# A mixture-of-experts block on one core: 14 shared tiles ahead of the routed experts and 7 behind them, where it was 15 and 6

**Profile.** How to read it: one execution, slowest core, us unless ns; L and a number is a source line. 1 busy time by engine, 2 the same in 40 slices (tenths; PEclk the granted TensorE clock), 3 DMA queues, 4 the chain that set the end, 5 groups by cost and what they waited for, 6 DMA issues and landing times.

```text
span 1774.9 us, 44532 instructions
## 1 busy us (share of the span) xinstructions
PE 1631.4 (92%) x16177; PEld 1352.0 (76%) x16241; DVE 1341.3 (76%) x2657; ACT 827.7 (47%) x1628; POOL 705.7 (40%) x622
## 2 busy tenths in 40 slices
PE   3469997999999999879999999999999999999997
PEld 2347675666667667658888888899999999999886
DVE  2559997999998998779988877555555555555786
ACT  3135553555555554445643766444444444444442
POOL 1177766666676677533205873000000000000576
PEclk9779998999999999979999999999999999999999
DMA  8051020010001000032354765111111111111465
GB/s 219 25 142 47 22 70 20 17 62 34 21 21 40 20 20 21 20 117 91 119 175 134 253 216 169 67 49 51 47 47 47 47 47 47 47 48 53 138 206 178
DMA packets 101207, 142.56 MB, mean 80 GB/s; under 512 B 9720, under 2 KB 87880, under 8 KB 100680
## 3 DMA queue, kind: packets, MB, share of 16 engines
q1 hardware_dynamic: 92392, 118.87, 21.1%
q0 software_dynamic: 7872, 21.51, 3.7%
q10 hardware_dynamic: 832, 0.64, 0.1%
HBM read 87.62 MB, written 53.36 MB: 79 GB/s over the span
## 4 chain that ended last, share of the span: by engine, by line
PE 42%; DVE 9%; issue 3%; POOL 2%; DMA 1%; ACT 0%; POOLq 0%; DVEq 0%; SPq 0%; ACTq 0%
PE f_ps L1414 7%; PE f_ps L1415 7%; PE f_ps L1416 7%; PE f_y L1426 7%; PE f_y L1428 7%; PE f_y L1427 7%; POOL f_arena L1923 2%; DVE f_hl L1601 2%; PE f_t L1375 1%; DVE top_r L1044 1%; DVE f_hh L1599 1%; DVE wr L1690 1%; DVE wr L1110 0%; DMA out_dram<-f_arena 0%; DVE wr L1697 0%
## 5 line engine op out<-in xcount | busy, mean ns | idle before, releaser
L751 POOL TENSOR_TENSOR wr<-wr,head_of 128x1312 f16<-128x1312 f16 x130 | 305.5, 2369 | 125.6 <-DVE wr L818 118.3
L1509 ACT ACTIVATE f_hf<-f_ps,b1T_r,scale_r 128x256 f32<-128x256 f32 x384 | 195.7, 559 | 303.9 <-PE f_ps L1416 303.9
L1923 POOL DMA_INDIRECT f_arena<-y_rows,slot x82 | 85.6, 1044 | 599.5 <-DMA y_rows<-f_out 570.6
L1509 ACT ACTIVATE f_hf<-f_ps,b1T_s,scale_s 128x256 f32<-128x256 f32 (+1 forms) x336 | 168.9, 555 | 210.8 <-PE f_ps L1416 148.4
L1414 PE MATMUL f_ps<-f_xh,wr 128*128 128x256 f16 x768 | 209.4, 273 | 0.2 <-issue 0.2
L1428 PE MATMUL f_y<-wr,f_hl 128*128 x768 | 209.3, 273 | 0.0
L1415 PE MATMUL f_ps<-f_xl,wr 128*128 128x256 f16 x768 | 209.3, 273 | 0.0
L1427 PE MATMUL f_y<-wr,f_hh 128*128 x768 | 209.3, 273 | 0.0
L1416 PE MATMUL f_ps<-f_xh,wr 128*128 128x256 f16 x768 | 209.3, 273 | 0.0
L1426 PE MATMUL f_y<-wr,f_hh 128*128 x768 | 209.3, 273 | 0.0
L1414 PE MATMUL f_ps<-f_xh,w1s 128*128 128x256 f16 (+1 forms) x672 | 181.7, 273 | 5.2 <-DVE f_xl L1592 5.0
(11 more groups left out here) (304 smaller groups left out, 3769.6 us busy)
## 6 DMA issues: line engine op xcount, KB each, us to landing
f_arena<-in_L_ffn_W_r_dram SPq DMA_DIRECT2D x64, 512.0 KB, 5.1
slot_rows<-wr SPq DMA_DIRECT2D x16, 784.0 KB, 3.7
f_rows<-slot_rows SPq DMA_DIRECT2D x48, 256.0 KB, 2.7
y_rows<-f_out SPq DMA_DIRECT2D x48, 256.0 KB, 2.2
wr<-in_L_ffn_W_s_dram SPq DMA_DIRECT2D x16, 512.0 KB, 4.5
wr<-in_txt_dram SPq DMA_DIRECT2D x2, 2048.0 KB, 14.1
part_rows<-f_out SPq DMA_DIRECT2D x15, 256.0 KB, 2.2
f_arena<-part_rows SPq DMA_DIRECT2D x15, 256.0 KB, 3.9
```

The costliest lines, as they stand in the source:

```text
L751: last = g.tensor_tensor(kbd[q][:, part], qk[q][:, 1, part].unsqueeze(1).to_broadcast([P, HG, SEQ]), head_of[:].unsqueeze(2).to_broadcast( ...
L1509: last = act.activation(hf[p % 2][:, j2, 0:cols], pair[p][:, j2, 0:cols], ACT.Gelu, bias=bias_of(2 * p + j2), scale=scale[:, 1:2])
L1923: g.indirect_dma_start(y[q][:, b], None, T["y"][:, :], bass.IndirectOffsetOnAxis(ap=T["slot"][:, which, t:t + 1], axis=0), bounds_check=NT ...
```

**Old kernel.**

| what | value |
|---|---|
| median of 3 runs | 1778.1 us |
| profiled execution: its own time / its span | 1776.77 us / 1774.9 us |
| TensorE matmul busy | 1631.4 us (92%) |
| VectorE / ScalarE / GpSimd busy | 1341.3 us (76%) / 827.7 us (47%) / 705.7 us (40%) |
| TensorE idle before the last tile's second product, until VectorE's add in that tile | 4.0 us, once |
| TensorE idle before the first sorted rows are turned, until their DMA | 1.4 us, once |
| scatter of tokens (L1907), 82 DMAs, issue to landing | median 3.7 us, from 965.4 us on |
| gather of routed results (L1923), 82 DMAs | 85.6 us busy, from 1653.4 us on |

**Reference program.**

```python
h_s = _experts_mlp(u, g_shared, W1_s, b1_s, W2_s, b2_s).sum(axis=-2)      # 2 shared experts, every token
scores = jax.nn.sigmoid(u @ centroids)
gpk, i_topk = jax.lax.top_k(scores, K)                                    # K = 2 of 8 routed experts
gk = gpk / scores.sum(axis=-1, keepdims=True)
routed_all = _experts_mlp(u, g_routed, W1_r, b1_r, W2_r, b2_r)
routed_topk = jnp.take_along_axis(routed_all, i_topk[..., None], axis=2)
h_r = (gk[..., None] * routed_topk).sum(axis=-2)
return u + h_s + h_r
```

**Modification.** The first stage has 14 shared tiles (0 to 13) and the last one 7. The weights of the 8 experts are split in six tiles, 8 to 13: experts 0; 1 and 2; 3 and 4; 5; 6; 7. Before it was seven tiles, 8 to 14: 0; 1 and 2; 3; 4; 5; 6; 7. The wait for the last group of scatters so stands in tile 13 and no more in tile 14, and the load of the first sorted rows as well. In ITEMS the seven late groups are spread anew, and the last one is the short group of 128 tokens. The loops over t on three engines are unrolled.

```diff
-EARLY = 15
+EARLY = 14
...
-    TWICE = SPLIT + 1
-    assert EARLY == 2 * EXPERTS - 1 and NT % 2 == 0
+    SPLITS = {SPLIT: (0,), SPLIT + 1: (1, 2), SPLIT + 2: (3, 4), SPLIT + 3: (5,), SPLIT + 4: (6,), SPLIT + 5: (7,)}
+    assert list(SPLITS) == list(range(SPLIT, EARLY)) and NT % 2 == 0
...
-    ITEMS = [EARLY, 0, 1, EARLY + 1, 2, 3, 4, EARLY + 2, 5, 6, EARLY + 3, 7, 8, 9, EARLY + 4, 10, 11, 12, EARLY + 5, 13, 14]
+    ITEMS = [EARLY, 0, 1, EARLY + 1, 2, 3, 4, EARLY + 2, 5, 6, EARLY + 3, 7, 8, 9, EARLY + 4, 10, 11, EARLY + 5, 12, 13, EARLY + 6]
...
                 tile(SPLIT)
-                R.load(sp, 1, True)
-                tile(TWICE)
-                R.load(sp, 2, True)
-                with sp.Fori(TWICE + 1, EARLY - 1) as t:
-                    R.load(sp, t - SPLIT + 1, True)
+                for t in range(SPLIT + 1, EARLY):
+                    R.load(sp, SPLITS[t][0], True)
                     tile(t)
+                    for e in SPLITS[t][1:]:
+                        R.load(sp, e, True)
                 t = EARLY - 1
-                R.load(sp, t - SPLIT + 1, True)
-                tile(t)
...
+                def splits(t):
+                    def parts(u):
+                        es = SPLITS[t]
...
+                        if u == 0 and es[0] >= EXPERTS - len(SENT):
+                            lo, hi = SENT[es[0] - (EXPERTS - len(SENT))]
+                            act.wait_ge(scattered[es[0] - (EXPERTS - len(SENT))], 32 * (hi - lo))
...
+                        if len(es) == 1:
+                            high(es[0])(u)
+                        else:
+                            high(es[u])(None)
+                    return parts
+                for t in range(SPLIT, EARLY):
+                    shared_tile(t, SHARED * t, splits(t))
...
-                shared_tile(SPLIT, SHARED * SPLIT, low(0))
-                shared_tile(TWICE, SHARED * TWICE, lambda u: low(1 + u)(None))
-                with dve.Fori(TWICE + 1, EARLY) as t:
-                    shared_tile(t, SHARED * t, low(t - SPLIT + 1))
+                for t in range(SPLIT, EARLY):
+                    es = SPLITS[t]
+                    shared_tile(t, SHARED * t, low(es[0]) if len(es) == 1 else lambda u: low(es[u])(None))
...
-                for k in AFTER[SHARED * LATE]:
+                for k in AFTER.get(SHARED * LATE, ()):
                     add(k)
```

More of the change, by code:

```diff
@@ L1125, in experts @@
     SPLIT = EXPERTS
-    TWICE = SPLIT + 1
-    assert EARLY == 2 * EXPERTS - 1 and NT % 2 == 0
+    SPLITS = {SPLIT: (0,), SPLIT + 1: (1, 2), SPLIT + 2: (3, 4), SPLIT + 3: (5,), SPLIT + 4: (6,), SPLIT + 5: (7,)}
+    assert list(SPLITS) == list(range(SPLIT, EARLY)) and NT % 2 == 0
     LAST_BLOCKS = TT - BLK * (GROUPS - 1)
-    ITEMS = [EARLY, 0, 1, EARLY + 1, 2, 3, 4, EARLY + 2, 5, 6, EARLY + 3, 7, 8, 9, EARLY + 4, 10, 11, 12, EARLY + 5, 13, 14]
+    ITEMS = [EARLY, 0, 1, EARLY + 1, 2, 3, 4, EARLY + 2, 5, 6, EARLY + 3, 7, 8, 9, EARLY + 4, 10, 11, EARLY + 5, 12, 13, EARLY + 6]
     AFTER = {2: (0, 1), 3: (2, 3), 4: (4, 5), 5: (6, 7), 6: (8, 9), 7: (10, 11), 8: (12, 13), 9: (14, 15), 10: (16, 17), 11: (18, 19), 12: (20,)}
-    assert sorted(ITEMS) == list(range(GROUPS)) and LATE == 6
+    assert sorted(ITEMS) == list(range(GROUPS)) and LATE == 7
     late = lambda k: ITEMS[k] >= EARLY
@@ L1562, in _ @@
                     shared_tile(t, SHARED * t, routing(t))
[L1563 to L1582, removed]
+                def splits(t):
+                    def parts(u):
+                        es = SPLITS[t]
+                        if u == 0 and es[0] == 0:
+                            act.wait_ge(S["y_ready"], DIRECT)
+                        if u == 0 and es[0] == 1:
+                            act.wait_ge(S["base_stored"], 16 * (PAIRS - FIRST_PAIR_OUT))
+                        if u == 0 and es[0] == 3:
+                            act.wait_ge(S["slots_done"], 1)
+                            act.wait_ge(S["gates_done"], 1)
+                        if u == 0 and es[0] >= EXPERTS - len(SENT):
+                            lo, hi = SENT[es[0] - (EXPERTS - len(SENT))]
+                            act.wait_ge(scattered[es[0] - (EXPERTS - len(SENT))], 32 * (hi - lo))
+                        if u == 0 and es[0] == EXPERTS - len(SENT):
+                            act.wait_ge(S["xn_stored"], 16 * (PAIRS - EARLY))
+                        if len(es) == 1:
[3 more added lines that the diff above has]
+                    return parts
```

**After the run.** The kernel now needs 0.61% less time.

The changed kernel takes 1770.5 us in the median of 11 runs (1767.0 to 1775.5), the kernel before 1781.7 us in 11 runs (1777.2 to 1783.2). The ratio is 0.9939, with a 95% interval of 0.9929 to 0.9948: 10.9 us less (0.0061 x 1781.7).

What follows compares the result with a forecast made beforehand. TensorE was taken to bound the expert stages, and the gathers on GpSimd only the end. A gain of 10.6 us there less 6.0 of charges (4.5, 0.5, 1) gave 4.6 us: 1773.5 us, range 1768.5 to 1778.5.

Steps and rivals of the forecast that it cites:

- The gain at the end: End of the kernel: gathers start and end about 21 us earlier, TensorE sets the end; a gain of 10.6 us.
- 4.0 us of idling: Near the end: TensorE's 4.0 us hold-up, while VectorE waits 3.98 us for a gather, goes away.
- 1.5 of clock: Behind that idling: the stretch at granted clock 0.70, 34 matmuls in 5 us where 46 fit, goes; 1.5 us.
- 5.1 of tail: Behind the last matmul: only 0.5 us for VectorE's last step and 2.6 to the end remain.
- The charge for the last scatter: Tile 13: expert 7's high half waits 9 us for the scatter, delaying the first routed matmul; 4.5 us lost.
- 1 us for a lower clock behind it: Hand-over to the routed tiles: a lower clock after TensorE's idling there, charged 1 us.
- the load of the first sorted rows waiting 1.5 us for the scatters: Tile 13: the load, at 1104.8 before, would be at 1083.4 and waits 1.5 us for the last scatter.
- The charge of 0.5 us for the second tile in which two experts are split: Early shared tiles: the second double tile of the weight splitting costs 0.5 us.
- The chance of 0.45 for a gain of over 0.3%: Whole kernel: faster 0.45, against 0.46 for within 0.3% and 0.09 for slower.

Runs made afterwards that it cites:

- The two kernels with a pause: The changed kernel with dependent GpSimd operations added: 11 ahead of the scatters, 1782.74 us, ratio 1.0006; or 22 ahead of the gathers, 1778.92 us, ratio 0.9981.

**Why the prediction was right, and where it was not.**

**The gain at the end (10.6 us forecast, 10.9 measured) is the cause of the outcome.** Before the change, the last rows of the 82 indirect gathers of routed results landed at 1770.0 us, 120.2 us after the last step of the routed tiles (1649.8): 3.6 us to the first issue at 1653.4, 113.5 us to the last one at 1766.9, of which GpSimd waited 5.1 us for a buffer of the ring to come free, and 3.1 us of landing. The six late shared tiles kept TensorE only until 1766.7, 5.5 us of waiting and slow clock included. With seven late tiles TensorE needs 132.6 us (1633.1 to 1765.7), more than the gathers, and they are hidden: the last one is issued at 1751.7. Three measurements show it. Taking the last 22 gathers out of the kernel before gave 1771.1 us, ratio 0.9935, the same as the change (0.9939). Taking the last 10 out of the changed kernel gave nothing (0.9945). And the late stage, from the last routed step to the end, grew by 10.5 us where 21.4 us of TensorE were added to it. Of these 10.9 us, 5.2 are the tail between the last matmul and the end (8.2 to 3.0 us) and 5.7 the idling of TensorE in front of the last product with the lower clock behind it. The prediction read both from the profile in the right size: 4.0 us of idling, 1.5 of clock and 5.1 of tail. The Trainium skill has this case in general form (Perfetto Trace Analysis, "Optimization Strategy"): where the most contended engine changes over time, interleaving the regimes can help. The trace agrees: in the routed tiles TensorE waits for nothing, and from 1684 us on the chain that ended last runs mostly through GpSimd and its gathers.

**The charge for the last scatter (4.5 us, with 1 us for a lower clock behind it) did not fall due: this step failed.** In the last early tile ScalarE writes the high half of expert 7's weights, over rows that the last scatter must have read. The prediction shifted that step by one tile, from 1096.95 to 1075.6, set it against the scatter's landing at 1084.9, and held that the wait of 9.3 us would hold TensorE up at the hand-over to the routed tiles. ScalarE was ready at 1080.7 and waited 1.51 us, and the last early tile took 23.5 us from result to result, where it had taken 23.7. Of the 7.8 us by which the wait was too long in the forecast, 5.1 come from the tiles being later: 2.3 us ahead of the first tile, 1.6 at tile 7, 0.3 at tile 8 and 0.8 in the two tiles in which two experts are split. The other 2.7 come from the scatters: they started 2.3 us later too and still ended 1.4 us sooner, as they took 112.0 us from first to last issue and not 115.8; and the last one landed within 2.5 us and not 3.7, which is the median of all. None of that is shown to be an effect of the change: in two other kernels whose code up to there is that of before, the scatters took 116.5 and 111.3 us, with the new splitting alone they took 116.3, and with the changed code 112.0, 113.2 and 115.5. So each of the two times that the prediction subtracted differs by 2 to 5 us from one execution to the next, and the 1.6 us at tile 7 were a stroke of luck of the one execution that it read.

**That a wait on this path can be dear was right, but some 4 us of it are free, which the prediction did not see.** These are the profiled executions, the tile counted from VectorE's result of the tile ahead to its own:

| kernel | ScalarE's wait for the last scatter, us | last early tile, us |
|---|---|---|
| before | none | 23.7 |
| changed | 1.51 | 23.5 |
| changed, without its last 10 gathers | 2.83 | 23.4 |
| changed, with its gathers later | 5.38 | 25.0 |
| changed, with its scatters later | 21.68 | 42.8 |

With the scatters put off TensorE idled 17.8 us more, and the gain was lost (ratio 1.0006). In each of the two last rows some 4 us of the wait do not reach TensorE (5.38 - 1.5 and 21.68 - 17.8; the longer one costs 1.5 us more than its idling, at a granted clock of 0.50). One reason is that ScalarE's next gelus aren't due yet: in the changed kernel it idled 1.83 us for TensorE right after the split. By this a wait of 9.3 us would have cost about 5.4 us of idling (worked out, not measured), so the charge fits its wait; the wait was wrong. The prediction also had the load of the first sorted rows waiting 1.5 us for the scatters. It is issued behind the load of the tile's base rows (1087.84 and 1088.33 us), 6 us after the scatters had landed.

**The charge of 0.5 us for the second tile in which two experts are split was about right.** From tile 8's result to tile 12's it takes 86.8 us and took 86.0. The new splitting alone, with 15 tiles first, ran at 0.9996 (0.9986 to 1.0006) of the time before.

**The total.** 1773.5 us was forecast, 4.6 us below the 1778.1 us of the first three runs; 1770.5 was measured, by the ratio 10.9 us below the kernel before, whose median of 11 runs is 1781.7. The gain was more than twice the forecast. That the time came within 3 us is partly luck: the charge was 5.5 us too high and the starting point 3.6 us too low. The chance of 0.45 for a gain of over 0.3% was too low for a term of 10.6 us that every row of the end carried and a charge that hung on two times from different parts of one trace.

**What stays open.** The new order of the late groups, with the short one last, was not run apart from the seventh late tile. That it matters much isn't to be expected, as the end before waited for the last of all 82 gathers in whatever order they come, but no run shows it.

**What to carry to other kernels.**

When a chain on a second engine (here 82 gathers, one each 1.3 us, with their start, their waits for buffers and their landing 120 us) can only start when a stage has ended, compare its length with the work of the first engine that is left behind that point: as long as the chain is longer, work moved behind its start is free up to the difference, here 10.9 of 21.4 us. The sign to look for is the first engine's idling on the second one's DMA in the last tile and a long tail behind the last matmul; both ends of the difference, the idling with its lower clock and the tail, count. And when a change moves a consumer towards its producer, don't take the margin from two absolute times of one execution to the microsecond: differences of 5 us in the tiles and 2.7 in the scatters decided here whether a wait was 9 us or 1.5.

**What was not expected of the hardware.**

- **A pause of TensorE of 4 to 7 us near the end is paid again in clock.** In the kernel before, matmuls started 0.21 us apart behind the 4.0 us of idling and not 0.11, and the granted clock of that stretch was 0.70 in the mean; without the last 10 gathers, 6.6 us of idling were followed by a stretch at 0.50. The two distances belong to the clock's two levels, 1.2 and 2.4 GHz. The Trainium skill says so too (TensorE: Matmul & The Clock Gate, "What's actually happening"): the clock is gated by recent activity, and has only a full and a half state. Being rid of that lower clock is 1.5 us of the 10.9 here.
- **The page's GpSimd time of a gather is its issue.** The last gather of the kernel before has a record of 1.01 us from 1766.92, and its rows were there 3.06 us after 1766.92, by the chain of waits. The Trainium skill explains it (Perfetto Trace Analysis, "DMA Instruction — SWDGE (GPSIMD)"): the record ends when the descriptors are made, not when the data is moved.
- **The two kernels with a pause began some 7 us quicker.** They have one more buffer, of 1 KB in each partition, and a fill of it. Their first tile's result is written at 801.7 and 802.9 us, in all the others at 808.1 to 810.4. In both, TensorE's wait for the embedding weights in the first 100 us is 13.8 and 14.1 us; in all the others it is 20.6 to 21.2. The row is this, in the kernel with the later scatters and in the changed kernel:

```profile
PE fr_h L404 <- DMA wr<-in_L_ffn_b_r_dram: 13.8, 1, 13.8
```

```profile
PE fr_h L404 <- DMA wr<-in_L_ffn_b_r_dram: 20.6, 1, 20.6
```

  Nothing in the code of that stage differs. Whether it is the place of the buffers in memory or something else was not tried. It means that the ratios of those two kernels hide about 7 us of what their pauses cost.
